# A GNN kernel whose last step is written out, with the first GCN layer's preparation placed group by group inside it

**Profile.** One profiled execution on the slowest core, in us unless ns is written; L12 is line 12 of the kernel. 1 busy time (PEld: TensorE's weight loads), 2 busy tenths in 40 slices (PEclk: granted clock), 3 DMA queues, 4 the chain that ended last, 5 costly groups with the idle time before them and its releaser, 6 DMA issues. The chain is left out here.

```text
span 1380.5 us, 17337 instructions
## 1 busy us (share of the span) xinstructions
PE 1274.5 (92%) x7202; PEld 709.8 (51%) x7202; DVE 402.6 (29%) x792; ACT 316.9 (23%) x452; POOL 46.4 (3%) x48
## 2 busy tenths in 40 slices
PE   2875999999999999999999999999999999659898
PEld 1754455554554555645556455564555545424445
DVE  7898013022130121301312113112130221472412
ACT  1898013112131121311312113121131221300100
POOL 4900000000000000000000000000000000000000
PEclk7899999999999999999999999999999999879899
DMA  3000200000000000000000000000000000130111
GB/s 94 1 1 1 60 1 0 0 0 0 0 0 0 0 0 0 0 0 0 0 0 0 0 0 0 0 0 0 0 0 0 0 0 0 46 93 0 35 29 32
DMA packets 23673, 13.59 MB, mean 10 GB/s; under 512 B 6076, under 2 KB 23254, under 8 KB 23393
## 3 DMA queue, kind: packets, MB, share of 16 engines
q1 hardware_dynamic: 21550, 12.28, 3.3%
q10 hardware_dynamic: 1698, 0.66, 0.2%
q0 software_dynamic: 400, 0.33, 0.1%
HBM read 9.42 MB, written 3.44 MB: 9 GB/s over the span
## 5 line engine op out<-in xcount | busy, mean ns | idle before, releaser
L628 PE MATMUL ps<-adj,hi 128*128 128x512 f16 (+2 forms) x2450 | 815.3, 353 | 31.1 <-DVE lo L1153 25.7
L630 PE MATMUL ps<-adj,lo 128*128 128x512 f16 (+2 forms) x2352 | 796.9, 353 | 0.0
L628 PEld LDWEIGHTS ps<-adj,hi 128*128 128x128 f16 x2450 | 238.3, 98 | 282.1 <-issue 46.2
L630 PEld LDWEIGHTS ps<-adj,lo 128*128 128x128 f16 x2352 | 229.5, 98 | 243.5 <-issue 23.8
L1065 DVE TENSOR_TENSOR ps<-ps,bias 128x512 f32<-128x512 f32 (+1 forms) x84 | 53.7, 640 | 547.8 <-PE ps L651 547.8
L793 ACT ACTIVATE scratch<-ps 128x512 f32<-128x512 f32 (+1 forms) x84 | 46.3, 552 | 655.3 <-DVE ps L1065 655.3
L642 PE MATMUL ps<-scratch,w 128*128 128x512 f32 (+2 forms) x336 | 141.0, 542 | 15.0 <-ACT scratch L785 15.0
L785 ACT ACTIVATE scratch<-ps,b1c,cols 128x512 f32<-128x512 f32 (+2 forms) x168 | 113.4, 722 | 156.6 <-PE ps L642 155.6
L651 PEld LDWEIGHTS ps<-w,scratch 128*128 128x128 f32 x1200 | 143.3, 192 | 6.3
L651 PE MATMUL ps<-w,scratch 128*128 128x128 f32 x1200 | 146.1, 275 | 0.0
L1058 DVE TENSOR_TENSOR scratch<-ps,scratch 128x512 f32<-128x512 f32 (+2 forms) x84 | 52.0, 619 | 189.5 <-PE ps L642 132.4
(11 more groups left out here) (124 smaller groups left out, 203.4 us busy)
## 6 DMA issues: line engine op xcount, KB each, us to landing
scratch<-rdeg_scratch SPq DMA_DIRECT2D x1, 1562.5 KB
scratch<-dinv_scratch SPq DMA_DIRECT2D x1, 1562.5 KB, 7.0
state<-in_x_dram SPq DMA_DIRECT2D x5, 256.0 KB, 4.7
scratch<-in_x_dram SPq DMA_DIRECT2D x5, 256.0 KB, 3.8
x_scratch<-state SPq DMA_DIRECT2D x5, 256.0 KB
state<-x_scratch SPq DMA_DIRECT2D x5, 256.0 KB
out_dram<-state SPq DMA_DIRECT2D x5, 256.0 KB
adj<-adj SPq DMA_DIRECT2D x1, 390.6 KB, 4.0
```

Of the source, the lines that this page charges most:

```text
L628: nc.tensor.matmul(bank, hi[:, k, :], adj[:, k, c0:c0 + n], start=(at == 0), stop=False)
L630: mm = nc.tensor.matmul(bank, lo[:, k, :], adj[:, k, c0:c0 + n], start=False, stop=(k == K_ORDER[-1][0]))
```

**Old kernel.**

| what | us |
|---|---|
| time, median of 3 | 1383.92 |
| the profiled execution | 1382.67 |
| its span | 1380.5 |
| PE busy (TensorE matmuls) | 1274.5 |
| DVE busy (VectorE) | 402.6 |
| ACT busy (ScalarE) | 316.9 |

**Reference program.**

```python
h = jnp.maximum(_layernorm(x), 0.0)
# _L0_gnn_ref
h = jnp.tanh(h @ W_in + b_in)
for _ in range(12):
    agg = segment_sum(h[src], dst) / deg
    diff = jnp.tanh(gelu(agg @ W1 + b1) @ W2 + b2)
    h = h + (diff - relu(clearance) * h) * 0.5
x = x + h
# _L1_gnn_ref, gcn_conv(x, W, b) = segment_sum((x @ W)[src] * dinv[src] * dinv[dst], dst) + b
h = jnp.maximum(_layernorm(x), 0.0)
x = x + gcn_conv(relu(gcn_conv(h, G1, gb1)), G2, gb2)
```

**Patch.** The loop over the steps runs eleven times, and the twelfth step is written out on each engine. Inside it, once a group's sum over edges is done, VectorE adds the loops to that group's columns of the adjacency. Two groups later it adds x to that group's state and takes its statistics. The factors of the norm rows are made for groups 0 to 2, then 3, then 4 to 6, by an integer first guess and three Newton rounds on VectorE, where a square root on ScalarE and a reciprocal stood. ScalarE makes the norm rows in place of the state, once the state has been stored to DRAM, and the hi part from them; VectorE makes the lo part. x is loaded, the state stored and the row of degree norms loaded by group. The scale of the second split is a bound from the squares of the weights and the bias, worked out during the first layer's sums, where it was the maximum of the rows; the last two groups' rows are made between the splits. A branch that streams the rest of an adjacency that doesn't fit moves from SyncE's queue to GpSimd's; with these inputs it isn't taken. The diff is cut to its core.

```diff
@@ -419,40 +425,23 @@
                              ).then_inc(s_norms_in, 16)
...
-            sp.wait_ge(s_aggT, NG * STEPS + OPEN)
+            for g in range(NG + 2):
+                if g < NG:
+                    sp.wait_ge(s_aggT, (STEPS - 1) * NG + g + 1 + OPEN)
+                    for sbuf, dram in rows(xload, x, g):
+                        sp.dma_start(sbuf, dram).then_inc(s_xr[g], 16)
+                if g >= 2:
+                    b = g - 2
+                    c0, n = SPANS[b]
+                    sp.wait_ge(s_x2, b + 1)
+                    for sbuf, dram in rows(state, x2_dram, b):
+                        sp.dma_start(dram, sbuf).then_inc(s_x2o[b], 16)
+                    sp.dma_start(row[:, c0:c0 + n], dinv_dram[c0:c0 + n].rearrange("(a n) -> a n", a=1).broadcast_to((128, n))
+                                 ).then_inc(s_dinv[b], 16)
...
+                sp.wait_ge(c_lo[1], g + 1)
...
+                    sp.dma_start(sbuf, dram).then_inc(s_x2i[g], 16)
...
@@ -681,17 +685,15 @@
                 for g in range(NG):
                     if 2 <= g < TAIL:
                         pe.wait_ge(c_aggT[layer], g - 1)
+                    if layer == 0:
+                        pe.wait_ge(s_diag, g + 1)
                     edge_sums(STEPS + layer, g, c_lo[layer], 0).then_inc(c_agg[layer], 1)
                     if g >= 1:
                         product(g - 1)
+                    if layer == 0 and g == 3:
+                        pe.wait_ge(s_sq, 1)
+                        nc.tensor.matmul(ps[:, 7, 0:1], ones_all, top[:, 0:1], start=True, stop=True).then_inc(s_sqT, 1)
                 product(TAIL)
-                if layer == 0:
-
-                    pe.wait_ge(s_mx, 1)
-                    nc.tensor.transpose(ps[0:1, 7, 0:P], part_max[:, 7:8], ident[:, :]).then_inc(s_mxT, 1)
-                    pe.wait_ge(s_mx, 2)
-                    nc.tensor.matmul(ps[:, 7, 128:129], ones_row, top[0:1, 0:1], start=True, stop=True
-                                     ).then_inc(s_mxT, 1)
 
 
@@ -796,29 +798,63 @@
...
+                def norm_rows(g, batch_):
+                    k0, nt = GROUPS[g]
+                    act.wait_ge(s_fac, batch_)
+                    act.wait_ge(s_x2o[g], 16 * parts(g))
+                    for k in range(k0, k0 + nt):
+                        last_ = nc.scalar.activation(state[:, k, :], state[:, k, :], ACT.Relu,
+                                                     bias=ln_b[:, k:k + 1], scale=ln_a[:, k:k + 1])
+                    last_.then_inc(s_t, 1)
+
+                def norm_hi(g):
+                    act.wait_ge(s_t, g + 1)
+                    nc.scalar.activation(tiles_of(hi, g), tiles_of(state, g), ACT.Copy).then_inc(c_hi[0], 1)
+
                 act.wait_ge(s_now, t + 1)
                 for g in range(1, NG):
+                    if last and g == TAIL:
+                        norm_rows(3, 2)
+                        act.wait_ge(s_agg, (t + 1) * NG)
+                        norm_hi(0)
                     if g >= 2:
                         tanh(g - 2)
                     gelu(g - 1)
-                gelu(TAIL)
-                act.wait_ge(s_agg, (t + 1) * NG)
-                for g in range(3):
-                    next_hi(g)
-                tanh(TAIL - 1)
-                for g in range(3, TAIL - 1):
-                    next_hi(g)
-                tanh(TAIL)
-                for g in range(TAIL - 1, NG):
-                    next_hi(g)
-
-            act.wait_ge(s_x2v, 1)
-            nc.scalar.activation(ln_a[:, :], ln_b[:, :], ACT.Sqrt).then_inc(s_x2s, 1)
+                    if last and g == 4:
+                        for b in range(3):
+                            norm_rows(b, 1)
+                if last:
+                    norm_hi(1)
+                    gelu(TAIL)
+                    norm_hi(2)
+                    tanh(TAIL - 1)
+                    norm_hi(3)
+                    tanh(TAIL)
+                    for g in range(4, NG):
+                        norm_rows(g, 3)
+                        norm_hi(g)
...
             act.wait_ge(s_top, 1)
             act.wait_ge(c_agg[0], NG)
             for g in range(NG):
+                act.wait_ge(s_z, g + 1)
                 nc.scalar.activation(tiles_of(hi, g), tiles_of(state, g), ACT.Copy, scale=top[:, 2:3]
-                                     ).then_inc(c_hi, 1)
+                                     ).then_inc(c_hi[1], 1)
@@ -1102,62 +1142,100 @@
...
+            def add_loops(g):
                 k0, nt = GROUPS[g]
...
+                last_.then_inc(s_diag, 1)
+
+            def add_input(g):
+                k0, nt = GROUPS[g]
+                k1 = min(k0 + nt, FULL)
+                dve.wait_ge(s_upd, STEPS * NG + g + 1)
+                dve.wait_ge(s_xr[g], 16 * parts(g))
...
                 V.scalar_tensor_tensor(out=state[:, k0:k1, :], in0=state[:, k0:k1, :], scalar=DT,
                                        in1=xload[:, k0:k1, :], op0=ALU.mult, op1=ALU.add).then_inc(s_x2, 1)
-            dve.wait_ge(s_x2, NG)
-            for g in range(NG):
-                last = row_statistics(g)
...
+                dve.wait_ge(s_x2, g + 1)
                 for i in range(nt):
+                    last_ = V.bn_stats(stats2[:, g % 3 * 4 + i, :], state[:, k0 + i, :])
+                link(last_)
+                for i in range(nt):
+                    last_ = V.bn_aggr(mv[:, k0 + i, :], stats2[:, g % 3 * 4 + i, :])
+                last_.then_inc(s_x2a, 1)
+                dve.wait_ge(s_x2a, g + 1)
+
+            def row_factors(k0, k1):
+                k_ = slice(k0, k1)
+                a_, b_, t_ = ln_a[:, k_], ln_b[:, k_], guess[:, k_]
+                link(V.tensor_scalar(b_, mv[:, k_, 1], EPS, None, ALU.add))
+                link(V.tensor_scalar(t_.bitcast(I32), b_.bitcast(I32), 1, None, ALU.arith_shift_right))
+                link(V.tensor_scalar(a_.bitcast(I32), t_.bitcast(I32), -1.0, float(0x5F3759DF), ALU.mult, ALU.add))
+                for _ in range(3):
+                    link(V.tensor_tensor(t_, a_, a_, ALU.mult))
+                    link(V.scalar_tensor_tensor(out=t_, in0=t_, scalar=-0.5, in1=b_, op0=ALU.mult, op1=ALU.mult))
+                    link(V.scalar_tensor_tensor(out=a_, in0=t_, scalar=1.5, in1=a_, op0=ALU.add, op1=ALU.mult))
+                link(V.scalar_tensor_tensor(out=a_, in0=a_, scalar=LN_SCALE, in1=dinv_col[:, k_], op0=ALU.mult,
+                                            op1=ALU.mult))
+                V.scalar_tensor_tensor(out=b_, in0=mv[:, k_, 0], scalar=-1.0, in1=a_, op0=ALU.mult, op1=ALU.mult
+                                       ).then_inc(s_fac, 1)
+
+            def norm_lo(g):
+                dve.wait_ge(c_hi[0], g + 1)
+                lo_of(g, state, None).then_inc(c_lo[0], 1)
+
+            def last_step(means, add_bias, update):
+                for g in range(TAIL):
+                    if g >= 2:
+                        add_bias(g - 2)
+                        update(g - 2)
+                    means(g)
+                    add_loops(g)
+                    if g >= 2:
+                        add_input(g - 2)
+                    if g == 4:
+                        row_factors(0, 12)
+                    if g == 5:
+                        row_factors(12, 16)
+                means(TAIL)
+                add_loops(TAIL)
+                add_bias(TAIL - 2)
+                update(TAIL - 2)
+                norm_lo(0)
+                add_input(TAIL - 2)
+                add_bias(TAIL - 1)
+                update(TAIL - 1)
+                norm_lo(1)
+                norm_lo(2)
+                add_input(TAIL - 1)
+                add_bias(TAIL)
+                update(TAIL)
+                add_input(TAIL)
+                row_factors(16, TILES)
+                for g in range(3, NG):
+                    norm_lo(g)
+
+            with dve.Fori(0, STEPS - 1) as t:
+                step(t, False)
+            step(STEPS - 1, True)
...
+                    if layer == 0:
+                        dve.wait_ge(s_dinv[g], 16)
...
-                        link(V.scalar_tensor_tensor(out=state[:, k0:k0 + nt, :], in0=a_, scalar=0.0, in1=d_,
-                                                    op0=ALU.max, op1=ALU.mult))
-                        V.tensor_reduce(part_max[:, g:g + 1], tiles_of(state, g), AX.X, ALU.max)
+                        V.scalar_tensor_tensor(out=state[:, k0:k0 + nt, :], in0=a_, scalar=0.0, in1=d_,
+                                               op0=ALU.max, op1=ALU.mult).then_inc(s_z, 1)
+                        dve.wait_ge(s_z, g + 1)
...
+                def next_layer_lo(g):
+                    dve.wait_ge(c_hi[1], g + 1)
+                    lo_of(g, state, top[:, 2:3]).then_inc(c_lo[1], 1)
+
                 for g in range(NG):
                     scaled(g)
-                    if g == 0 and layer == 1:
-                        dve.wait_ge(s_x2i, 16 * (NG + 1))
-                    if g >= 1:
```

(162 more changed lines are left out.)

11 lines of the change are left out of this document (removed).

**Forecast.** PE was taken to bound the kernel, standing still where the change acts. From 1383.9 us, 17.5 before the first layer and 8 between the layers gave 1358.4, taken as 1359 for small waits on stores; range 1354 to 1366.

**Outcome.** Change in run time: -1.7%.

The changed kernel takes 1360.79 us, the median of 4 runs (1357.19 to 1362.37), beside 1383.47 us before (1382.52 to 1383.93). The ratio is 0.9833, with a 95% interval of 0.981 to 0.9856: 22.7 us faster. The profiled execution took 1362.37 us, with a span of 1360.7; it is the slowest of the four, with a mean granted clock of 0.981 where the fastest had 0.987.

The account below looks back on a forecast made before the run.

Parts of the forecast that it names:

- larger term: Before the first layer: its first sum ends near 1217 us instead of 1234.5, saving 17.5 us.
- second term: Between the layers: the second layer's first sum ends near 1306.5 us instead of 1314.8, saving 8 us more.
- waits on stores: Small waits, for which the forecast took 1359 us where its sum gave 1358.4.
- The first turn: From the twelfth step to the first layer: preparation hidden under the last step's sums, saving 17.5 us.
- delay the end of the last step by 3.5 us: Work put ahead of the last means makes PE finish the twelfth step near 1200 us instead of 1196.3.
- eleven small instructions of factors: Factor operations ahead of the last means on VectorE, about 0.2 us each, part of some 3.5 us of delay.
- The second turn: Between the layers: without the maximum's round trip PE restarts near 1295 us and keeps its clock, saving 8 us.
- the way to no gain: ScalarE's rows wait serially for stores queued behind row loads, some 12 us a group for the last three; kernel at 1384.

**Why the prediction was right, and which term was mis-sized.**

**The outcome.** The forecast was 1359 us, with a range of 1354 to 1366, and the kernel took 1360.79, against 1383.47 before. The main cause is that PE no longer stands idle while VectorE prepares the first GCN layer, as most of that preparation now lies under the sums of the last step: before, one wait of 25.18 us stood there; now PE waits 4.58 us ahead of the last hidden product and 4.31 and 0.71 us inside the first sum. With the same new work placed behind the last step and not between its groups, the kernel took 1379.2 us, some 18 more than the changed one; part of this, 3 to 5 us by an estimate from its trace, comes from that run's late lo parts. The second cause is the turn between the layers: with the maximum put back in place of the bound, and the rows made ahead of the splits, it took 1370.49 us where the changed kernel, at 0.9833 of the kernel before, would take 1361.3. That the total came out nearer to the forecast (1.8 us above it) than its larger term did (3.2 us too large) is in part luck: the second term gave 0.7 us more than forecast, and 0.6 us had been added for waits on stores that did not come.

**The first turn, forecast at 17.5 us saved, gave 14.3.** This is the term that was mis-sized. Its mechanism holds, and so do most of its steps. The forecast had x, statistics and factors of the fourth group delay the end of the last step by 3.5 us. It named eleven small instructions of factors, and there are 14, yet the delay is 3.1 us at full clock, as VectorE had stood idle for 1.77 us there before: from the first product behind the last sum to the end of the last step's products it took 7.66 us before (1188.62 to 1196.28), and 10.79 to the layer's start with PE kept busy by fillers (1192.43 to 1203.22). The changed kernel needs 12.84 (1191.56 to 1204.40). The forecast's sum holds nothing for the clock at this turn, and this is what it had wrong. The change replaced one long idle stretch by two of 4.3 to 4.6 us, and behind each the granted clock was low: 0.61 from 1200 to 1205, and 0.50 from 1215 to 1220. With 16 filler matmuls in each, the clock stayed at 1.00, the time from the end of the last sum to the first scaling fell from 31.96 or 31.41 us, in two traces, to 28.33, in two more, and the kernel took 1357.48 us beside 1361.22 without them (medians of 5; the 95% intervals overlap at their edges). The 28.33 are 17.9 us less than the 46.24 of before, close to the 17.5 that had been forecast for this turn.

Two things at this turn stood in no forecast. The forecast put the wait of 25.18 us down to the loops, x, the statistics and the norm rows, but VectorE began the loops only at 1203.27, 7.0 us into it. Until then it ended the last updates and made lo parts: the loop's twelfth pass also split the state for a thirteenth step that does not come, and the change left that out: in the run with the new work behind the last step the loops of the adjacency begin 10.17 us after the last sum, not 14.65. So up to 4.5 us of what VectorE had to do in the long wait were dropped and not hidden; no run drops this split alone, so its share of the 14.3 is open. And the second idle stretch, of 4.31 us, ends with the lo part of the fourth group, which began at 1214.21, though its hi part was ready at 1206.08: in VectorE's program it stands behind the factors of the last three groups. To move it ahead of them was not tried.

The Trainium skill, page "TensorE: Matmul & The Clock Gate", section "Part 1: The HAM clock gate (the "warmup" mystery)", states that an idle array falls back to 1.2 GHz, half its rate, until it has been busy again, and that the point of the change varies from run to run with the same kernel. The traces agree: the granted clock is 0.50 behind the second idle stretch, and the same code at this turn took 30.53, 31.41 and 31.96 us in three traces without fillers. In the trace of 30.53, 7 matmuls of the first sum stood at the lower clock behind that stretch, in the other two 14 each.

**The second turn, forecast at 8 us saved, gave 8.7.** The last scaling of the first layer and the first of the second lay 21.58 us apart before and 12.84 after. PE starts the second layer 0.56 us after its last product and the clock stays at 1.00, as forecast. The part is independent of the first: put alone into the kernel before, it gave 9.0 us (1375.38 against 1384.42), with the same 12.82 us.

**What the forecast named as the way to no gain did not come.** It was that the norm rows wait in series for each group's store, queued behind loads of the norm row. In the changed kernel all three waits of ScalarE ahead of norm rows end with the factors, and the stores of 256 KB land in 2.8 us. ScalarE takes 1.65 us for four tiles of norm rows and 0.63 for the hi part, some 2.2 us a group of four tiles, where 1.8 was forecast. As the last group has one tile, the last three groups together took 5.23 us (1214.33 to 1219.56), and three times 1.8 is 5.4: the sum came out right.

**No table had to be loaded for the new work on ScalarE.** Relu and copy now stand between tanh and gelu in the last step, and no table load appears there: the profile has 11 loads on gelu's line after and 12 before, one for each pass of the loop, and the load for the square root, 1.28 us at 1202.33 before, is gone. The Trainium skill, page "ScalarE: Activation LUTs", section "Table sets: the hidden batching unit", says that such cheap functions are in every set; this trace agrees.

**A part of the difference between single traces isn't the change's.** The changed kernel's profiled execution is 2.9 us late already at the end of the twelfth step's sums; 2.7 of these it has by the first step, behind the building of the adjacency, which the change leaves alone. In six other traces that point lies between 1189.59 and 1192.43. Why it moves was not settled; single traces were therefore compared by stage.

**What to carry to other kernels.**

When one engine prepares for the next phase while the bottleneck stands still, lay that preparation between the last pieces of the phase before, group by group, and count what stays behind: what depends on the last group, and what now stands ahead of the last group's own chain. A step written out by itself is also the place to drop what the loop's last pass made for a pass that doesn't come. Where an engine works in program order, look for pieces that stand behind work they don't need. When a global value, such as a maximum, only fixes a scale, a bound that can be had early lets the next phase start on its first groups. And after cutting one long wait, look at the short ones that are left: here two of over 4 us cost their own length and 3.1 to 3.6 us more in a lowered clock.

**What the runs showed of the hardware that was not expected.**

PE can gain from work that nobody needs: 32 matmuls of 128x512, 7.2 us of PE time placed in stretches where it had nothing to do, took 3.3 to 3.7 us off the kernel's median, and 3.1 to 3.6 off the stretch in which they stand (31.41 and 31.96 us without them, 28.33 twice with them). They delayed nothing, as both batches ended (1194.31 plus 3.62, 1207.88 plus 3.62) ahead of the waits' ends at 1199.05 and 1212.35. And a half clock doesn't show as a wait: between 1215 and 1220 the changed kernel's PE counts as busy for 5.00 of 5.00 us, with 12 matmuls, while the same stretch at full clock holds 21 in 4.54 us.
